# Time mixing by feature: the recurrence on 128 partitions, the residual added by the matrix engine, the statistics one group further ahead

**Trace summary.** One profiled execution on the slowest core, in us unless ns is written; L12 is line 12 of the kernel. 1 busy time (PEld: TensorE's weight loads), 2 busy tenths in 40 slices (PEclk: granted clock), 3 DMA queues, 4 the chain that ended last, 5 costly groups with the idle time before them and its releaser, 6 DMA issues. The chain is left out here.

```text
span 1096.7 us, 40020 instructions
## 1 busy us (share of the span) xinstructions
PE 967.6 (88%) x12420; PEld 769.7 (70%) x12420; DVE 937.2 (85%) x3456; ACT 759.3 (69%) x1971; POOL 493.0 (45%) x949
## 2 busy tenths in 40 slices
PE   3699888888959999999999999977777699999997
PEld 1366665566647999999999999866666456666664
DVE  1888999899967999999999999879999788888884
ACT  1688888888947777777777777644444377777774
POOL 1656676667613333332332332245555444444542
PEclk9899999999978999999999999989999799999999
DMA  5700000000000000000000000000000000000000
GB/s 204 252 7 7 1 1 0 0 0 0 2 1 2 3 0 0 0 0 0 0 0 0 0 0 1 3 1 0 0 0 0 1 9 16 14 14 16 16 15 19
DMA packets 6724, 16.63 MB, mean 15 GB/s; under 512 B 2631, under 2 KB 5607, under 8 KB 5863
## 3 DMA queue, kind: packets, MB, share of 16 engines
q1 hardware_dynamic: 6080, 15.67, 4.3%
q10 hardware_dynamic: 576, 0.13, 0.1%
HBM read 12.22 MB, written 3.05 MB: 14 GB/s over the span
## 5 line engine op out<-in xcount | busy, mean ns | idle before, releaser
L1312 ACT ACTIVATE e_hidden<-bank,consts 128x372 f32<-128x372 f32 x512 | 262.2, 567 | 65.8 <-PE bank L1223 61.2
L1250 PE MATMUL bank<-e_hidden,consts 128*64 128x186 f32 x2048 | 213.2, 321 | 0.0
L1223 PE MATMUL bank<-e_xt,w_hi 128*64 128x372 f16 x1024 | 174.0, 323 | 0.0
L1223 PE MATMUL bank<-e_xt,w_lo 128*64 128x372 f16 x1024 | 173.6, 323 | 0.0
L1250 PEld LDWEIGHTS bank<-e_hidden,consts 128*64 128x64 f32 x2048 | 152.8, 137 | 1.3
L258 POOL TENSOR_TENSOR var_eps<-variances,eps 93x4 f32<-93x4 f32 x128 | 28.2, 220 | 238.2 <-DVE variances L246 230.6
L262 POOL TENSOR_TENSOR rstd<-var_eps,neghalf 93x4 f32<-93x4 f32 x128 | 129.0, 1008 | 10.0
L313 POOL TENSOR_TENSOR norm_parts<-normed,norm_parts 93x256 f16<-93x256 f32 x128 | 85.9, 671 | 56.3 <-DVE norm_parts L295 54.4
L220 DVE BATCH_NORM_STATS2 stats<-residual 93x6 f32 (+1 forms) x512 | 86.4, 209 | 19.4 <-DMA residual<-tokens 19.1
L862 POOL TENSOR_TENSOR a_kmask<-a_k,consts 128x752 f32<-128x752 f32 x64 | 91.4, 1447 | 3.6 <-ACT a_k L761 3.1
L1356 DVE COPY e_weights<-bank 128x372 f32<-128x372 f32 x128 | 69.3, 542 | 19.3 <-PE bank L1237 15.3
(11 more groups left out here) (224 smaller groups left out, 2802.5 us busy)
## 6 DMA issues: line engine op xcount, KB each, us to landing
pixels<-in_x SPq DMA_DIRECT2D x4, 1536.0 KB, 8.5
out<-residual SPq DMA_DIRECT2D x32, 93.0 KB
residual<-in_txt SPq DMA_DIRECT2D x2, 1232.0 KB
consts<-in_f SPq DMA_DIRECT2D x1, 2418.5 KB, 23.9
consts<-in_f SPq DMA_DIRECT2D x1, 500.5 KB, 3.7
residual<-tokens SPq DMA_DIRECT2D x12, 32.0 KB, 2.1
consts<-in_f SPq DMA_DIRECT2D x1, 376.0 KB, 14.4
residual<-tokens ACTq DMA_DIRECT2D x4, 32.0 KB, 2.9
```

The costliest lines, as they stand in the source:

```text
L1223: last = nc.tensor.matmul(bank[HB + c % AHEAD][s * D:(s + 1) * D, 0:N], w[:, c * 128 + s * D:c * 128 + (s + 1) * D], xt[:, p, 0:N], start= ...
L1250: last = nc.tensor.matmul(of_pair(YB + j % 2)[s * D:(s + 1) * D, e, :], w2[:, c, :], hid[:, c % RING, s * HALF:(s + 1) * HALF], start=c % ...
L1312: nc.scalar.activation(hid[:, c % RING, :], bank[HB + c % AHEAD][:, 0:N], ACT.Gelu, bias=b1[:, c:c + 1], scale=1.0 / WS0).then_inc(s_g, 1)
```

**Old kernel.**

| What | us |
|---|---|
| profiled execution | 1099.62 |
| its span | 1096.7 |
| first to last of the 32 clips (L1591), the stretch of the time mixing | 718.8 to 864.6 |
| two successive clips of the steady part | start at 782.16 and 786.77 |
| busy from 790 to 810: TensorE / ScalarE / GpSimd | 14.32 / 9.70 / 11.21 of 20 |
| the 16 projection matmuls of one group (192 columns each, L1493), start of the first to start of what follows | 782.25 to 783.58 |
| add to the residual on VectorE (L1624), mean of one | 0.410 |
| turning the quotients on TensorE (L1505), two of 93 columns, first start to last end | 784.45 to 784.77 |

**Computes.**

```python
def _L1_attn_ref(x, time_w, time_mix_k, time_mix_v, time_mix_r, Wk, Wv, Wr, Wo):
    xx = jnp.pad(x, ((0, 0), (1, 0), (0, 0)))[:, :-1]        # the token before
    xk = x * time_mix_k + xx * (1.0 - time_mix_k)            # xv, xr alike
    ...
    k = jnp.exp(jnp.clip(xk @ Wk, -60.0, 30.0))
    v = xv @ Wv
    r = xr @ Wr
    sum_k = jnp.cumsum(k, axis=1)
    kv = k * v
    ...
    wkv = jnp.einsum('tu,buc->btc', W, kv)                   # W: a lower-triangular matrix over time
    rwkv = jax.nn.sigmoid(r) * wkv / sum_k
    return rwkv @ Wo

h = h + _L1_attn_ref(_layernorm(h, axis=-1), ...)
```

**Modification.** Receptances are multiplied separately and come out with the features of two batch entries on 128 partitions and 2 x 93 tokens along the row; the two sums over time are multiplied with data and matrix exchanged, so that they come out in the same layout. Denominators, reciprocals and quotients then run on 128 x 186 in place of 93 x 256, and the quotient needs no turning and no copy. The residual is multiplied by the identity into the output's bank, the product with `wo` accumulates on it, and ScalarE copies the sum back. Statistics and root run for group i + 5 in step i, where they ran for i + 4; the turn runs for i + 4 where it ran for i + 3, the sums for i + 2 where they ran for i + 1, and the orders within the steps of all engines are new.

```diff
@@ -1447,23 +1447,23 @@
...
+        er = k.sb("t_exp_r", [128, 2, 2 * T])
+        den = k.sb("t_den", [128, 2 * T])
+        inv = k.sb("t_inv", [128, 2 * T])
+        rw = k.sb("t_rw", [128, 2, 2 * T])
+        KV, R, SUM, XB, OUT = 0, 2, 4, 6, 7
...
@@ -1473,119 +1473,145 @@
                 pe.wait_ge(s_kv, g + 1)
 
                 wait(pe, s_rw, g - 1)
-                nc.tensor.matmul(bank[SUM + p][0:T, 0:GB * D], k.time[:, :], kv[:, p, :, :].rearrange("p b e -> p (b e)"),
-                                 start=True, stop=True)
-                nc.tensor.matmul(bank[SUM + p][0:T, GB * D:2 * GB * D], k.c("tri")[0:T, :],
-                                 ek[:, p, :, :].rearrange("p b e -> p (b e)"), start=True, stop=True).then_inc(s_sum, 1)
+                for m, (x, w) in enumerate(((kv, k.time[:, :]), (ek, k.c("tri")[0:T, :]))):
+                    for s in range(2):
+                        last = nc.tensor.matmul(bank[SUM + p][:, (2 * m + s) * T:(2 * m + s + 1) * T],
+                                                x[:, p, 2 * s:2 * s + 2, :].rearrange("p b e -> p (b e)"), w,
+                                                start=True, stop=True)
+                last.then_inc(s_sum, 1)
 
             def multiply(g, p):
                 if not exists(g):
                     return
                 pe.wait_ge(s_xt, g + 1)
+
+                wait(pe, s_raw, g - 1)
+                wait(pe, s_v, g - 1)
                 for b in range(GB):
-                    if b % 2 == 0:
-
-                        wait(pe, s_raw, 2 * g - 2 + b // 2 + 1)
-                        wait(pe, s_er, 2 * g - 2 + b // 2 + 1)
-                        wait(pe, s_v, 2 * g - 2 + b // 2 + 1)
-                    terms = [(1, k.hi["kvra"]), (1, k.lo["kvra"]), (0, k.hi["kvrb"]), (0, k.lo["kvrb"])]
                     for m, (at, w) in enumerate(terms):
-                        last = nc.tensor.matmul(bank[KVR + b // 2][0:T, b % 2 * 3 * D:(b % 2 + 1) * 3 * D],
-                                                xt[:, p, b, at:at + T], w[:, :], start=m == 0, stop=m == 3)
-                    if b % 2 == 1:
-                        last.then_inc(s_kvr, 1)
-
-            def turn_quotients(g, p):
+                        last = nc.tensor.matmul(bank[KV + p][0:T, b * 128:(b + 1) * 128], xt[:, p, b, at:at + T],
+                                                w[:, 0:2 * D], start=m == 0, stop=m == 3)
+                last.then_inc(s_kvm, 1)
+
+                wait(pe, s_er, g - 1)
+                batches = xt[:, p, :, :].rearrange("p (s h) t -> p h s t", h=2)
+                for m, (at, w) in enumerate(terms):
+                    for h in range(2):
+                        last = nc.tensor.matmul(bank[R + p][h * D:(h + 1) * D, 0:2 * T], w[:, 2 * D:3 * D],
+                                                batches[:, h, :, at:at + T], start=m == 0, stop=m == 3)
+                last.then_inc(s_rm, 1)
+
+            def residual(g):
+                if not exists(g):
+                    return
+
+                wait(pe, n.added, g)
+                nc.tensor.matmul(bank[OUT][0:T, 0:GB * D], k.c("ident")[0:T, 0:T],
+                                 k.H[:, group(g), :].rearrange("t b e -> t (b e)"), start=True, stop=True)
+
+            def output(g, p):
                 if not exists(g):
                     return
                 pe.wait_ge(s_rw, g + 1)
-
-                wait(pe, s_rt, g)
                 for s in range(2):
-                    last = nc.tensor.transpose(bank[RT][:, s * T:(s + 1) * T],
-                                               rw[:, p, 2 * s:2 * s + 2, :].rearrange("p b e -> p (b e)"),
-                                               k.c("ident")[0:T, 0:T])
-                last.then_inc(s_rtr, 1)
-
-            def output(g, p):
-                if not exists(g):
-                    return
-                pe.wait_ge(s_rt, g + 1)
-
-                wait(pe, n.added, g)
-                for s in range(2):
-                    last = nc.tensor.matmul(bank[OUT][0:T, s * 128:(s + 1) * 128], rt[:, p, s * T:(s + 1) * T],
-                                            k.c("wo"), start=True, stop=True)
+                    last = nc.tensor.matmul(bank[OUT][0:T, s * 128:(s + 1) * 128], rw[:, p, s * T:(s + 1) * T],
+                                            k.c("wo"), start=False, stop=True, skip_group_check=True)
                 last.then_inc(s_out, 1)
 
             def steps(i, p):
                 q = 1 - p
+                output(i, p)
                 multiply(i + 2, p)
-                sums(i + 1, q)
-                turn_quotients(i, p)
-                output(i, p)
-                if exists(i + 3):
-
-                    wait(pe, s_xt, i + 3)
-                    n.turn(pe, i + 3, q, k.half(XB))
-
-            pipeline(pe, steps, -4, 2, NG - 6)
+                if exists(i + 4):
+
+                    wait(pe, s_xt, i + 4)
+                    n.turn(pe, i + 4, p, k.half(XB))
+                residual(i + 1)
+                sums(i + 2, p)
+
+            pipeline(pe, steps, -5, 2, NG - 6)
 
         @block.scalar
         def _(act):
             def steps(i, p):
-                q = 1 - p
-                if exists(i):
-                    act.wait_ge(s_rtr, i + 1)
-
-                    wait(act, s_out, i - 1)
-                    nc.scalar.activation(rt[:, p, :], bank[RT][:, 0:2 * T], ACT.Copy).then_inc(s_rt, 1)
                 g = i + 2
                 if exists(g):
+                    act.wait_ge(s_kvm, g + 1)
+
+                    wait(act, s_clip, g - 1)
+                    nc.scalar.activation(raw[:, p, :, :], keys_values(p, 0), ACT.Exp, scale=1.0 / WS1).then_inc(s_raw, 1)
+
+                    wait(act, s_kv, g - 1)
+                    nc.scalar.activation(v[:, p, :, :], keys_values(p, 1), ACT.Copy, scale=1.0 / WS1).then_inc(s_v, 1)
+                if exists(i):
+                    act.wait_ge(s_out, i + 1)
+                    nc.scalar.activation(k.H[:, group(i), :], bank[OUT][0:T, 0:GB * D].rearrange("p (b e) -> p b e", b=GB),
+                                         ACT.Copy).then_inc(n.added, 1)
+                if exists(g):
+                    act.wait_ge(s_rm, g + 1)
 
                     wait(act, s_den, g - 1)
-                    wait(act, s_kv, g - 1)
-
-                    wait(act, s_clip, g - 1)
-                    for b in range(2):
-                        act.wait_ge(s_kvr, 2 * g + b + 1)
-                        nc.scalar.activation(raw[:, p, 2 * b:2 * b + 2, :], kvr(b, 0), ACT.Exp, scale=1.0 / WS1).then_inc(s_raw, 1)
-                        nc.scalar.activation(er[:, p, 2 * b:2 * b + 2, :], kvr(b, 2), ACT.Exp, scale=-1.0 / WS1).then_inc(s_er, 1)
-                        nc.scalar.activation(v[:, p, 2 * b:2 * b + 2, :], kvr(b, 1), ACT.Copy, scale=1.0 / WS1).then_inc(s_v, 1)
-                if exists(i + 3):
-                    act.wait_ge(n.tr, i + 4)
-
-                    wait(act, s_kvr, 2 * (i + 2))
-                    nc.scalar.activation(xt[:, q, :, 1:TE], k.turned(XB), ACT.Copy).then_inc(s_xt, 1)
+                    nc.scalar.activation(er[:, p, :], bank[R + p][:, 0:2 * T], ACT.Exp, scale=-1.0 / WS1).then_inc(s_er, 1)
                 n.high_by_scalar(act, i + 4, p)
+                if exists(i + 4):
+                    act.wait_ge(n.tr, i + 5)
+
+                    wait(act, s_rm, i + 3)
+                    nc.scalar.activation(xt[:, p, :, 1:TE], k.turned(XB), ACT.Copy).then_inc(s_xt, 1)
 
             act.wait_ge(s_set, 1)
-            pipeline(act, steps, -4, 2, NG - 6)
+            pipeline(act, steps, -5, 2, NG - 6)
 
         @block.gpsimd
         def _(pool):
             def steps(i, p):
-                n.root(pool, i + 4, p)
                 if exists(i + 2):
                     g = i + 2
                     pool.wait_ge(s_clip, g + 1)
-                    pool.wait_ge(s_v, 2 * g + 2)
+                    pool.wait_ge(s_v, g + 1)
 
                     wait(pool, s_sum, g - 1)
                     nc.gpsimd.tensor_tensor(kv[:, p, :, :], ek[:, p, :, :], v[:, p, :, :], ALU.mult).then_inc(s_kv, 1)
                 n.low(pool, i + 4, p)
+                n.root(pool, i + 5, 1 - p)
 
             nc.gpsimd.memset(xt[:, :, :, :].rearrange("p a b c -> p (a b c)"), 0.0).then_inc(s_set, 1)
             pool.wait_ge(s_set, 1)
-            pipeline(pool, steps, -4, 2, NG - 6)
+            pipeline(pool, steps, -5, 2, NG - 6)
 
         @block.vector
         def _(dve):
+            def denominators(g, p):
+                if not exists(g):
+                    return
+                dve.wait_ge(s_sum, g + 1)
+                dve.wait_ge(s_er, g + 1)
+
+                wait(dve, s_inv, g)
+                nc.vector.scalar_tensor_tensor(den[:, :], er[:, p, :], 1.0, bank[SUM + p][:, 2 * T:4 * T], ALU.add,
+                                               ALU.mult).then_inc(s_den, 1)
+
+            def inverses(g, p):
+                if not exists(g):
```

(73 more changed lines are left out.)

**Estimate beforehand.** VectorE was taken to bound the time mixing before, a loop through four engines after: its terms sum to 5.75 us a step, 1.15 more; 32 groups make 37 us, filling about 4, giving 1142 us, range 1118 to 1165.

**After the run.** New time over old: 1.0545, so slower.

The changed kernel takes 1160.99 us (median of four runs, 1160.0 to 1161.93) where the kernel before took 1100.74 us (four runs): 1.0545 times the time, with a 95% interval of 1.0521 to 1.057. That is 60.25 us more.

The account below looks back on a forecast made before the run.

Parts of the forecast that it names:

- the ring: Time mixing: a loop through four engines within one step, not overlapping the next; 5.75 us a step, 1.15 more than before.
- VectorE bound the stage before, and the change relieves it: Time mixing: VectorE busy 19.61 of 20 us before; alone it would need about 3.6 us a step after.
- exponential, copy and clip: ScalarE's exponential and copy in each time-mixing step: about 0.84 us, with the clip hidden behind the copy.
- the handing over: Handing over between the engines along the chain of one time-mixing step: about 0.35 us in all.
- The other terms: Rest of the step's chain: output 0.5 us, projection about 1.1, kv 0.73, low half 0.67, residual 0.44, sums about 0.8.
- The strongest way to the other side: Time mixing: GpSimd and ScalarE get ahead; TensorE or VectorE sets about 3.9 us a step, about 1080 us; faster 0.07.

**Why the prediction was right about the ring and wrong about the size of a step.**

**The main cause.** The change is slower because its new orders put four engines into one closed ring in each step: TensorE's turn of the next normalised group waits for the low half of that group on GpSimd, which stands behind the product of keys and values, which needs what TensorE has just projected, by way of ScalarE and VectorE. TensorE stood idle 1.82 us before the turn in one step of the profile (816.01 to 817.83). With the turn alone moved one step later, and all the rest of the change kept, the kernel took 1081.31 us in place of 1160.99.

**How the 60 us are made up.** The measured times cut it into parts. With 14 products that nobody reads put on TensorE before the turn, so that it waited less and the clock stayed at 1.00, the changed kernel took 1116.73 us: 1160.99 - 1116.73 = 44.3 us are what the fallen clock cost. From there to the 1081.31 us with the later turn are 35.4 us that the ring costs at full clock. Against the kernel before, which took 1100.86 us beside these two, the change without the ring is worth 19.6 us. Together: 44.3 + 35.4 - 19.6 = 60.1 us.

**What the forecast said, step by step.**

- *VectorE bound the stage before, and the change relieves it.* This held: the reciprocal went from 1.749 to 1.304 us (1.27 was expected), and with the later turn a step takes 4.11 us in place of 4.70. The relief was put somewhat too high: VectorE was busy 3.85 us a step where about 3.6 was forecast.
- *The new orders close a ring, and the turn waits for the low half in every step.* This held: between 750 and 850 us the turn waits for it 14 times in 14 steps. Moving the turn took the loss away, and so did moving only ScalarE's high half and GpSimd's low half to the front of their steps, with TensorE's program untouched (1101.92 us).
- *The ring takes 5.75 us, and the time is 1142 us.* This step failed, in two ways that worked against each other. At full clock the ring takes 5.28 us (the step with the unread products put in). The turn held the residual back 0.17 us and not 0.33. The way from the start of the exponential to the turn took 2.23 us (815.60 to 817.83) where 2.59 were put down: exponential, copy and clip were over after 0.70 us and not 0.84, and the handing over took about 0.15 us and not 0.35. The other terms were right within 0.07 us. The sum had no term for the granted clock, and no reason for leaving it out; that was the larger miss: it fell to 0.50 in whole steps, which then took 7.9 us, and the mean step was 6.75 us. The forecast was therefore 19 us short.
- *The range of 1118 to 1165 us.* It held the result, but partly by luck: the ring alone, without the fall of the clock, gives 1116.73 us, just below the range.
- *The strongest way to the other side.* It was that ScalarE and GpSimd get ahead, so that only the busiest engine counts, at about 1080 us. This did not happen under the changed orders. The kernel with the later turn comes to that time, 1081.31 us, though TensorE still waits there about 0.4 us a step for ScalarE's copy of the output.

**The clock.** Before, TensorE was busy 14.32 of 20 us (790 to 810) at a granted clock of 1.00. After the change it waits up to 1.9 us in one piece before the turn, and the clock goes back and forth between its two levels, 2.4 and 1.2 GHz; at the lower one the projections, sums and outputs, all on the ring, take longer. The Trainium skill, "TensorE: Matmul & The Clock Gate", section "What's actually happening", says that a gate between the clock's source and the array passes fewer pulses when TensorE has not been busy lately. The trace agrees: with the same ring and the wait filled by products, the clock was 1.00 in every stretch of 20 us from 730 to 850.

**What to carry to other kernels.**

When operations are moved between steps of a software pipeline, follow each wait through all engines' orders and ask whether it reaches back to something that the same engine issued in the same step. If it does, and that engine has too little other work to do meanwhile, the step lasts as long as the chain and the engine's own operations one after the other, however short each operation has become; one step of distance, as with the later turn (4.11 us a step against 6.75), gives the overlap back. A wait on TensorE may have to be priced twice, once as a wait and once by what the work behind it takes at the lower clock: here the second part (44.3 us) was larger than the first (35.4 us).

**What the runs showed of the hardware.**

Useless work made the kernel faster: 14 products of 192 columns a step, which nobody reads, brought the changed kernel from 1160.99 to 1116.73 us, with a clock of 1.00 in place of 0.59 to 0.82 (stretches of 20 us from 730 to 850). The clock fell although no single wait before the turn was longer than 1.9 us. Before the change TensorE had two shorter waits a step, 0.4 and 0.8 us, and the clock was 1.00 from 750 to 850 us. TensorE's waits before, from 740 to 831 us (in total, times, longest):

```profile
PE bank L1493 <- ACT t_xt L1559: 15.3, 20, 0.8
PE bank L1517 <- ACT t_rwt L1542: 8.6, 19, 0.5
```

A VectorE operation took twice as long beside one of GpSimd: with GpSimd's low half moved to the front of its step, the clip of 93 x 256 values took 0.59 us in the 24 steps in which the low half was running for its first 0.43 to 0.45 us, and 0.29 us in the seven in which the two did not meet.

Sixteen f16 products of 128 columns start 0.056 us apart at full clock (814.50 to 815.34 us) and 0.107 us apart at half (767.68 to 769.28), where those of 192 columns started 0.083 us apart before the change (782.25 to 783.50). The distances are as 128 to 192, so these short products, each with a new weight load of 93 columns, still scale with their columns.
